# Smaller steps and another load order in a four-part transformer block on eight cores

### Which function is being tuned?

```python
def reference(x, cond, ...):                      # x: (32, 32, 256)
    x = x + attn(cond_layer(x, cond))             # two small layers, 16 heads of 16
    return x + ffn(cond2_layer(x, cond))          # large layer, 16 heads of 128; then ternary FFN

cond_layer:  scale, shift = split(emb @ W_emb + b_emb)
             xn = rms_norm(x) * g * (1 + scale) + shift
             q, k, v = xn @ W_qkv;  q, k = rms_norm(q), rms_norm(k)
             o = softmax(q k^T / 4) v;             return o + o @ W_out
attn:        q, k, v = x @ w_qkv.T + b;  o = causal_softmax(q k^T / 4) v;  return o @ w_out.T + b_out
cond2_layer: shift1, scale1, gate1, shift2, scale2, gate2 = split(emb @ ada_w + ada_b)
             x1 = layer_norm(x) * (1 + scale1) + shift1
             x  = x + gate1 * (attention(x1 @ qkv_w + qkv_b) @ out_w + out_b)
             x2 = layer_norm(x) * (1 + scale2) + shift2
             return x + gate2 * (gelu(x2 @ ffn_w1 + b1) @ ffn_w2 + b2)
ffn:         xq = int8 steps of rms_norm(x) * w;   wq = ternary steps of w / mean(|w|)
             gate, up = split(xq @ wq_gate_up);    h = relu(gate)^2 * up
             return int8_steps(h) @ wq_down
```

### What was edited?

Weights of the keys get loads of their own ahead of those of queries and values, in both small layers. In the causal layer the `ada` products are cut into quarters and placed in other gaps, one of the four value copies goes from ScalarE to VectorE, and the input and bias parts of `y2` stand ahead of `head_out(2)`, in banks of their own per half. Statistics, `xmod`, the turn and the copies to `xmT` go in two halves, the second copy on VectorE; group 0's keys and the first two blocks of the feed-forward begin on the first half. Group 1's weights are loaded ahead of gate and up, `wdn` behind group 2's. The size sums of gate and up are made beside group 1, that of `wdn` beside group 2. Two zero matmuls are added at the start; five are gone (one ahead of `o2T`, two ahead of group 0, two ahead of the feed-forward).

```diff
-            ("in_w_qkv1_k0", w_qkv1[:, 0, :], a["w_qkv1"][0]),
-            ("in_w_qkv1_k1", w_qkv1[:, 1, :], a["w_qkv1"][1]),
-            ("in_w_qkv2", w_qkv2[:, :, :], a["w_qkv2"]),
+            ("in_w_k1", w_qkv1[:, K1, :, :], a["w_k1"]),
+            ("in_w_qv1", w_qkv1[:, Q1:V1 + 1, :, :], a["w_qv1"]),
             ("in_w1_fold", w1_fold[:, :, :], a["w1_fold"]),
+            ("in_w_k2", w_qkv2[:, K1, :, :], a["w_k2"]),
             ("in_w1_apply", w1_apply[:, :, :], a["w1_apply"]),
+            ("in_w_qv2", w_qkv2[:, Q1:V1 + 1, :, :], a["w_qv2"]),
...
             ("in_w_qkv_g0", w_qkv[0][:, :, :, :], a["w_qkv"][0]),
+            ("in_w_qkv_g1", w_qkv[1][:, :, :, :], a["w_qkv"][1]),
             ("in_wgu", wgu[:, :, :], a["w_gate_up"]),
-            ("in_wdn", wdn[:, :, :], a["w_down"]),
-            ("in_w_qkv_g1", w_qkv[1][:, :, :, :], a["w_qkv"][1]),
             ("in_w_out0", w_out[:, 0:H // 2, :], a["w_out"][0]),
             ("in_w_qkv_g2", w_qkv[2][:, :, :, :], a["w_qkv"][2]),
+            ("in_wdn", wdn[:, :, :], a["w_down"]),
...
-            keep_warm(5, 7)
+            keep_warm(7, 7)
...
-            ada(0, 0)
+            ada(0, 0, 1)
             turn(1)
-            keep_warm(1, 1)
+            ada(0, 1, 2)
...
+            ada(0, 2, 3)
             pe.wait_ge(sem("qT_kept2"), 1)
             pe.wait_ge(sem("kT_kept2"), 2)
             scores(2)
...
-            ada(0, 1).then_inc(sem("mod_made0"), 1)
+            ada(0, 3, 4).then_inc(sem("mod_made0"), 1)
+
+            loaded(pe, "in_rows")
+            pe.wait_ge(sem("shifted2"), 1)
+            for c in range(2):
+                mm(y2_ps[c], xT[:, c, :], ident[:, :], start=True, stop=False)
+                mm(y2_ps[c], ones[0:1, :], b_out[0:1, COLS[c]], start=False, stop=False)
             head_out(2)
-            ada(2, 0).then_inc(sem("mod_made_scale2"), 1)
+            ada(2, 0, 1)
             turn(2)
-            loaded(pe, "in_rows")
-            pe.wait_ge(sem("mod_kept0"), 1)
-            for k in range(KD):
-                mm(y2_ps[:, k * P:(k + 1) * P], xT[:, k, :], ident[:, :], start=(k == 0), stop=False)
-            mm(y2_ps, ones[0:1, :], b_out[0:1, :], start=False, stop=False)
+            ada(2, 1, 2).then_inc(sem("mod_made_scale2"), 1)
             loaded(pe, "in_w_out2")
             pe.wait_ge(sem("oT_kept2"), 1)
-            for r in range(KD):
-                last = mm(y2_ps, oT[:, r, :], w_out2[:, r, :], start=False, stop=(r == KD - 1))
-            last.then_inc(sem("x1_made"), 1)
+            for c in range(2):
+                for r in range(KD):
+                    last = mm(y2_ps[c], oT[:, r, :], w_out2[:, r, COLS[c]], start=False, stop=(r == KD - 1))
+                last.then_inc(sem("x1_made"), 1)
...
+                if g == 0:
+                    for k in range(KD):
+                        pe.wait_ge(sem(f"xmT_kept1_{k}"), 1)
+                        for h in range(HG):
+                            last = mm(kh_ps[0][:, h * N:(h + 1) * N], w_qkv[0][:, k, 1, h * DH:(h + 1) * DH], xmT[:, k, :],
+                                      start=(k == 0 and h == 0), stop=(k == KD - 1 and h == HG - 1))
...
             feature_major(1)
-            keep_warm(2, 7)
...
             feature_major(2)
-            keep_warm(2, 7)
             loaded(pe, "in_w_ff1")
+            pe.wait_ge(sem("xmT_kept2_0"), 1)
+            forward(0, 0)
+            forward(1, 0)
+            pe.wait_ge(sem("xmT_kept2_1"), 1)
...
-                fill_values(2, j * B // 2, (j + 1) * B // 2)
+                fill_values(2, j, 2 * j + 1)
...
-                if g == 0:
+                if g == 1:
                     loaded(act, "in_wgu")
                     for k in range(KD):
                         weight_size(k, wgu[:, k, :])
+                if g == 2:
+                    loaded(act, "in_wdn")
+                    weight_size(KD, wdn[:, :, :])
...
+                    if l == 2 and j == 0:
+                        dve.wait_ge(sem("v_made2"), 1)
+                        seq = slice((B - 1) * T, B * T)
+                        V.tensor_copy(vblk[1][seq, :, B - 1, 0:HD], heads(v_ps[1][seq, :])).then_inc(sem("vblk_made2"), 1)
...
+                for cols in COLS:
+                    V.scalar_tensor_tensor(xmod[:, cols], xm[:, cols], rstd[:, n - 1:n], shift[:, cols], ALU.mult, ALU.add
+                                           ).then_inc(sem(f"xmod_made{n}"), 1)
+            def keep_xmT(n, k):
+                dve.wait_ge(sem(f"xmT_made{n}"), k + 1)
+                V.tensor_copy(xmT[:, k, :], xmT_ps[n][k]).then_inc(sem(f"xmT_kept{n}_{k}"), 1)
```

More of the change, by code:

```diff
@@ L63 @@
     "pack1": (P, N1), "pack3": (P, N3), "rows": (P, NR),
-    "w_emb": (2, P, KD, D), "w_qkv1": (KD, P, 3 * D), "w1_fold": (P, KD, D), "w1_apply": (P, KD, D), "w_qkv2": (P, KD, 3 * D), "w_out2": (P, KD, D),
+    "w_emb": (2, P, KD, D), "w_k1": (P, KD, D), "w_qv1": (P, 2, KD, D), "w1_fold": (P, KD, D), "w1_apply": (P, KD, D), "w_k2": (P, KD, D), "w_qv2": (P, 2, KD, D), "w_out2": (P, KD, D),
     "ada_w": (NA, P, KD, ADA), "w_gate_up": (P, KD, 2 * F), "w_down": (P, KB, D),
@@ L94, in build @@
         qkv_b, ffn_b1 = (part(pack3, AT3, n) for n in ("qkv_b", "ffn_b1"))
-        w_emb, w_qkv1, w_qkv2 = sb("w_emb", [P, 2, KD, D]), sb("w_qkv1", [P, KD, 3 * D]), sb("w_qkv2", [P, KD, 3 * D])
+        w_emb, w_qkv1, w_qkv2 = sb("w_emb", [P, 2, KD, D]), sb("w_qkv1", [P, 3, KD, D]), sb("w_qkv2", [P, 3, KD, D])
         w1_fold, w1_apply = sb("w1_fold", [P, KD, D]), sb("w1_apply", [P, KD, D])
@@ L132, in build @@
         hm, hi = sb("hm", [P, HG]), sb("hi", [P, HG])
-        w_fold = w_qkv1
-        hT = w_qkv1[:, :, :].rearrange("p k n -> p (k n)")[:, 0:KF * N].rearrange("p (k n) -> p k n", k=KF)
+        K1, Q1, V1 = range(3)
+        w_fold = w_qkv1[:, K1, :, :]
+        qkv1_room = w_qkv1[:, :, :, :].rearrange("p c k n -> p (c k n)")
+        hT = qkv1_room[:, 0:KF * N].rearrange("p (k n) -> p k n", k=KF)
         xc = sb("xc", [P, D])
@@ L146, in build @@
         wsum, wstat = sb("wsum", [P, 3]), sb("wstat", [P, 6])
-        qkv1_room = w_qkv1[:, :, :].rearrange("p k n -> p (k n)")
         sizes_room = [qkv1_room.bitcast(BF16)[:, 0:2 * F], qkv1_room.bitcast(BF16)[:, 2 * F:4 * F],
                       emb_room.bitcast(BF16)[:, 0:KB * D].rearrange("p (k n) -> p k n", k=KB)]
-        qkv2_room = w_qkv2[:, :, :].rearrange("p k n -> p (k n)")
+        qkv2_room = w_qkv2[:, :, :, :].rearrange("p c k n -> p (c k n)")
         rg, hid = qkv2_room[:, 0:F], qkv2_room[:, F:2 * F]
@@ L174, in build @@
         oT_ps, o2T_ps = bank(3, B, 2, T, cols=B * 2 * T), bank(2, KD, N, cols=KD * N)
-        y2_ps = bank(0, cols=D)
+        y2_ps, y2_all = [bank(4, cols=P), bank(5, cols=P)], ps[:, 4:6, 0:P]
         K_COLS, Q_COLS, V_COLS = slice(D, 2 * D), slice(0, D), slice(2 * D, 3 * D)
@@ L179, in build @@
         ada_ps, gate2_ps = [bank(0), bank(3), bank(2)], bank(6, cols=D)
-        xmT_ps = {1: bank(4, cols=D), 2: bank(5, cols=D)}
+        xmT_ps = {1: [bank(6, cols=N), bank(7, cols=N)], 2: [bank(5, cols=N), bank(4, cols=N)]}
         kh_ps, qh_ps = [bank(0), bank(2)], [bank(1), bank(3)]
@@ L328, in _, with ada @@
             keep_warm(2, 7)
+            loaded(pe, "in_w_k1")
             for k in range(KD):
-                loaded(pe, f"in_w_qkv1_k{k}")
                 pe.wait_ge(sem("xn_made"), k + 1)
-                last = mm(k_ps, xn[:, k, :], w_qkv1[:, k, K_COLS], start=(k == 0), stop=(k == KD - 1))
+                last = mm(k_ps, xn[:, k, :], w_qkv1[:, K1, k, :], start=(k == 0), stop=(k == KD - 1))
             last.then_inc(sem("qk_made"), 1)
[L334 to L340, removed]
-                loaded(pe, f"in_ada{c}")
-                return accumulate(gate2_ps if c == 2 and part else ada_ps[c][:, cols], [(cond_rep[:, k, :], ada_w[:, c, k, cols]) for k in range(KD)])
+            loaded(pe, "in_w_qv1")
+            accumulate(q_ps, [(xn[:, k, :], w_qkv1[:, Q1, k, :]) for k in range(KD)]).then_inc(sem("qk_made"), 1)
+            accumulate(v_ps[0], [(xn[:, k, :], w_qkv1[:, V1, k, :]) for k in range(KD)]).then_inc(sem("v_made1"), 1)
+            def ada(c, first, end):
+                loaded(pe, f"in_ada{c}")
+                for q in range(first, end, 2 if (end - first) % 2 == 0 else 1):
+                    n = 2 * P if (end - first) % 2 == 0 else P
+                    cols = slice(q * P, q * P + n)
+                    dst = gate2_ps if c == 2 and q >= 2 else ada_ps[c][:, cols]
+                    last = accumulate(dst, [(cond_rep[:, k, :], ada_w[:, c, k, cols]) for k in range(KD)])
+                return last
             def fold(rr):
-                accumulate(bank(FOLD_BANKS[rr], cols=D), [(w1_fold[:, k, rr * P:(rr + 1) * P], w_qkv2[:, k, K_COLS]) for k in range(KD)]
+                accumulate(bank(FOLD_BANKS[rr], cols=D), [(w1_fold[:, k, rr * P:(rr + 1) * P], w_qkv2[:, K1, k, :]) for k in range(KD)]
                            ).then_inc(sem("fold_made"), 1)
@@ L398, in _ @@
```

(148 more changed lines are left out.)

### What does the profiler show before the change?

How to read it: one execution, slowest core, us unless ns; L and a number is a source line. 1 busy time by engine, 2 the same in 40 slices (tenths; PEclk the granted TensorE clock), 3 DMA queues, 4 the chain that set the end, 5 groups by cost and what they waited for, 6 DMA issues and landing times.

```text
span 97.1 us, 2079 instructions; the slowest of 8 cores (94.9 to 97.1 us)
## 1 busy us (share of the span) xinstructions
PE 87.9 (90%) x830; PEld 65.7 (68%) x830; DVE 57.2 (59%) x154; ACT 32.9 (34%) x82; POOL 13.0 (13%) x37
## 2 busy tenths in 40 slices
PE   5898989988949989979999999999998999989970
PEld 2485738677836859479589959976873999435450
DVE  0755287513854470264559697178687996866960
ACT  5120385204450134996031321403006782205000
POOL 3775044030000023000000000000000900000000
PEclk9999999999999999999999999999999998888886
DMA  2999999999999999999999998100000000000001
GB/s 52 159 305 283 302 336 328 338 292 363 340 308 338 316 332 329 310 356 337 324 321 297 364 321 300 74 0 0 0 0 0 7 0 0 0 0 0 3 0 54
DMA packets 3753, 18.91 MB, mean 195 GB/s; under 512 B 544, under 2 KB 928, under 8 KB 2464
## 3 DMA queue, kind: packets, MB, share of 16 engines
q1 hardware_dynamic: 3600, 18.72, 60.6%
q10 hardware_dynamic: 144, 0.07, 0.2%
HBM read 18.65 MB, written 0.13 MB: 193 GB/s over the span
## 4 chain that ended last, share of the span: by engine, by line
PE 48%; DMA 32%; SPq 10%; DVE 5%; issue 2%; ACT 1%; DVEq 0%
DMA w_qkv_g<-in_w_qkv 32%; PE ps L305 23%; SPq L240 10%; PE ps L311 8%; PE ps L513 6%; PE ps L573 4%; PE ps L502 3%; PE ps L492 1%; PE ps L522 1%; PE ps L598 1%; DVE xg L974 1%; DVE stats L981 1%; DVE w_emb L972 1%; DVE xmod L857 1%; PE ps L452 0%
## 5 line engine op out<-in xcount | busy, mean ns | idle before, releaser
L311 PE MATMUL ps<-warm 128*128 128x512 bf16 x54 | 16.4, 444 | 1.1 <-POOL warm L249 1.1
L305 PE MATMUL ps<-xmT,w_qkv_g 128*128 128x128 f32 x128 | 15.2, 277 | 0.6 <-DMA w_qkv_g<-in_w_qkv 0.5
L305 PEld LDWEIGHTS ps<-xmT,w_qkv_g 128*128 128x128 f32 x128 | 14.7, 192 | 1.2 <-DMA w_qkv_g<-in_w_qkv 0.7
L311 PEld LDWEIGHTS ps<-warm 128*128 128x128 bf16 x54 | 5.8, 109 | 7.1 <-issue 4.8
L873 DVE TENSOR_TENSOR qh<-ps,pack 128x512 f32<-128x512 f32 x4 | 2.8, 692 | 8.3 <-PE ps L305 5.9
L305 PE MATMUL ps<-w_qkv_g,xmT 128*128 128x512 f32 x16 | 7.6, 599 | 0.0
L686 ACT ACTIVATE kh<-ps,pack 128x128 f32<-128x128 f32 x16 | 4.6, 368 | 8.2 <-PE ps L305 8.2
L305 PE MATMUL ps<-ada_w,cond_rep 128*128 128x256 f32 x24 | 6.2, 388 | 0.0
L294 POOL TENSOR_TENSOR xc<-mod,rows 128x256 f32<-128x256 f32 x1 | 1.4, 1376 | 33.6 <-DVE mod L822 33.6
L513 PE MATMUL ps<-w_out,aT 128*128 128x256 f32 x24 | 5.9, 388 | 0.0
L513 PEld LDWEIGHTS ps<-w_out,aT 128*128 128x128 f32 x24 | 4.4, 190 | 1.0 <-issue 0.5
(11 more groups left out here) (179 smaller groups left out, 150.2 us busy)
## 6 DMA issues: line engine op xcount, KB each, us to landing
w_qkv_g<-in_w_qkv SPq DMA_DIRECT2D x4, 1536.0 KB, 31.9
w_out<-in_w_out SPq DMA_DIRECT2D x2, 1024.0 KB, 34.4
w_ff<-in_w_ff SPq DMA_DIRECT2D x2, 1024.0 KB, 41.7
ada_w<-in_ada_w SPq DMA_DIRECT2D x3, 512.0 KB, 15.1
wgu<-in_w_gate_up SPq DMA_DIRECT2D x1, 1408.0 KB, 23.2
rows<-in_rows SPq DMA_DIRECT2D x1, 1280.0 KB, 14.1
w_qkv<-in_w_qkv SPq DMA_DIRECT2D x2, 384.0 KB, 6.8
w_qkv<-in_w_qkv SPq DMA_DIRECT2D x1, 768.0 KB, 8.8
```

Source lines behind the costliest of these rows:

```text
L305: last = mm(dst, w, m, start=(k == 0), stop=(k == len(pairs) - 1))
L311: mm(ps[:, b, :], warm[:, :], warm[:, :].unsqueeze(1).broadcast_to([P, 4, P]), start=True, stop=True)
```

### What were the times without the change?

| what | before |
|---|---|
| median of 3 runs | 98.88 us (98.47 to 99.14) |
| the profiled execution's own time | 98.82 us |
| its span, slowest core (core 1) | 97.1 us |
| spans of cores 0 to 7 | 97.0, 97.1, 95.1, 95.6, 95.1, 95.6, 94.9, 95.4 us |
| TensorE busy | 87.9 us, 90% of the span |
| VectorE, ScalarE, GpSimd busy | 57.2, 32.9, 13.0 us |
| TensorE busy from 42.2 to 59.6 us | 17.4 of 17.4 us |
| the chain's DMA piece | group 1's weights, ends at 42.15 us |
| `y2`: input part and bias part on TensorE | 0.71 us at 30.43, 0.69 us at 31.07 |
| ScalarE's copies of values, second layer | 0.79 us at 26.04, 0.80 us at 27.30 |
| VectorE's stats, TensorE's turn | `stats1` 0.43 us at 32.93, `xmod` 0.49 us at 34.25 |

### What did the forecast say?

TensorE, busy 90% of the span, was taken to set the end; first layer 0.5, way into the large stage 2.2, group 1's weights 0.5 and second turn 0.5 summed to 3.7 us, so 95.2 us, range 93.5 to 96.8.

### Faster or slower?

Change in run time: -1.4%.

| | before | after |
|---|---|---|
| median of 12 runs | 99.03 us | 97.88 us |
| ratio after to before | | 0.9859 (95%: 0.9829 to 0.9888) |
| spans of cores 0 to 7 in the profiled run | 97.0, 97.1, 95.1, 95.6, 95.1, 95.6, 94.9, 95.4 us | 95.4, 95.6, 93.8, 95.7, 95.7, 96.5, 95.4, 94.0 us |

The change made the kernel faster by 1.4%, where 3.7 us were forecast. The ratio is taken over runs in the faster of two states alone (about 1.4 us); the medians of all 12 runs lie 1.15 us apart. On this chip the cores that ended last, in both kernels, also ran at a granted clock near 0.81 from about 79 us to the end. From the feed-forward to the end the slowest core took 22.3 us before and 22.1 us after, so this stretch makes little difference between the two.

The account below looks back on a forecast made before the run.

Parts of the forecast that it names:

- together 2.2 us: Way into the large stage, second layer's values to group 0: filled wait, earlier output projection and halved work save 2.2 us.
- 0.4 us forecast: Ahead of the second layer's values: a value copy leaves ScalarE, so head_out starts about 0.4 us earlier.
- 0.95 us were forecast: Output projection: follows the turn with only a quarter of `ada` between, saving about 0.95 us more.
- 0.9 us were forecast: Between `y2` and group 0: halved statistics, `xmod`, turn and copy, and earlier keys save about 0.9 of 2.9 us.
- The first layer: First layer's start: 0.5 us gained by the wait that goes and the shorter quarter ahead of the first turn.
- forecast wait of 0.37 us: First layer: a 0.37 us wait ended by the weights' second half goes, as keys are a third of those bytes.
- Group 1's weights: Large stage, group 1: its weights no longer come last, so 0.55 us of waiting goes.
- Group 2's weights: Large stage, group 2: its weights land some 2 us earlier than before and should come just in time.
- The second turn and its copy: Ahead of the feed-forward: turn and copy, 0.45 and 0.44 us, overlap by halves, as does `xmod`, saving 0.5 us.
- size sums: Beside groups 1 and 2: they cost nothing, as ScalarE is idle there.
- The strongest rival: Group 0 and feed-forward: without zero matmuls TensorE's clock falls, adding near 5.8 us, ending at 101 us; no separate chance given.

### Why was the prediction wrong?

The change was forecast to save 3.7 us and to end at 95.2 us; it saved 1.4% and ended at 97.88 us. The direction was right, the size was not.

**The main cause.** The gain was eaten by TensorE's own instruction stream. Its instructions arrive by DMA in blocks, and ahead of the 700th instruction in the trace stands the edge of a block. In the kernel before, TensorE came to this instruction 3.1 to 4.7 us after the packet with the block had ended. The change brought it there only 0.1 to 0.5 us after the packet's end, and TensorE goes on no sooner than about 1.3 us after it. So all eight cores stand still for 0.91 to 1.18 us in the middle of the second turn of heads, and on some of them the clock then falls to its lower level for some microseconds, which costs another 1.2 to 1.5 us there. With the zero matmuls ahead of the first scores cut into 106 more instructions and no other edit, which moves the edge elsewhere, TensorE came to the edge 3.1 to 4.2 us after the packet's end, the pause was gone on every core, the clock no longer fell there, and the kernel went from 0.9952 to 0.972 of the kernel before on the same chip: 2.3 us, of which 0.3 us lie ahead of the first scores. That the packet comes late because weights fill the DMA queue is likely, but no run took the weights away.

**The step that failed** is the term of "together 2.2 us" for the way into the large layer: the values' product, the output projection and group 0 would come earlier because waits and work moved off the path. Each move was real: the wait ahead of the second values went, and the stretch from the first scores to the second layer's values became 0.45 us shorter (0.4 us forecast). But from the first scores to group 0 the changed kernel needs 21.39 us on the mean of the cores, and the kernel before 21.19 us: nothing was left. The prediction counted engines and loads and took it that an instruction is always there when its engine is free; the pause and the clock behind it, which it had at nothing, cost 1.7 us of this stretch on the mean.

**What was mis-sized beside it.** With the edge moved by the 106 instructions, the same stretch takes 19.71 us, so the term is worth 1.48 us and not 2.2 us. The output projection follows the second values in 2.82 us instead of 3.55 us, 0.73 us less, where 0.95 us were forecast. From there to group 0 it takes 3.70 us instead of 4.00 us, where 0.9 us were forecast: the 1.89 us of `ada(1)` end on TensorE at the very moment at which the first half of `xmod` is ready, and a half of 128 columns doesn't cost half (copy to `xmT` 0.30 us against 0.44 us whole).

**The first layer** gained more than the 0.5 us forecast: the first scores start at 14.04 us instead of 15.00 us on the mean. Both edits have a part in it. With the two loads swapped back the scores started at 15.01 us, and with five zero matmuls instead of seven, which the prediction had booked as a cost, 0.39 us later. The forecast wait of 0.37 us ahead of the keys was read on the slowest core; in the kernel before six of the eight cores have no such wait, and there the products of the embedding were slow instead (2.62 to 3.30 us over all cores before, 1.95 to 2.27 us after). The slowest core itself gained nothing here: its first scores came at 14.51 us before and, on another core, at 14.80 us after, because the products of queries and values waited 1.47 us for their load.

**Group 1's weights** were forecast at 0.55 us. That wait was read on the slowest core of the profile; on six of the eight cores the stage took 5.87 or 5.88 us and held no such wait, against 6.50 us on that core. The mean fell by 0.13 us. Group 2's weights came in time, as forecast. **The second turn and its copy**, in halves, ahead of the feed-forward, were forecast at 0.5 us and gave 0.24 us. The second product for the size sums and the work beside it cost 0.2 us between group 1 and the second turn, where nothing was booked.

**The strongest rival**, that TensorE's clock falls before group 0 and the feed-forward because zero matmuls were taken out, was half right. The clock did fall ahead of group 0 on some cores, but not for that reason: without the pause it stayed at 1.0 there on every core with the same ones missing, and ahead of the feed-forward it fell on none.

### What carries over to other kernels?

When a change brings an engine with thousands of instructions forward, look for "issue" gaps without a releaser in the middle of a run of equal instructions, at the same instruction on every core: here that was code arriving late, and the number of instructions ahead decided where it hit. What helped was to move the edge by cutting filler work into more instructions. No run gives a rule for the right place, and a move can harm: 80 more instructions ahead of the kernel before made two pauses where there had been none. So try a placement, and compare when the packet ends with when the engine comes to the edge. Compare stages over all cores, not on the slowest alone: a wait that only that core has is no gain for the rest.

### What did the runs show of the hardware?

Two pauses that 80 more instructions made in the kernel before lie 256 TensorE instructions apart, behind 443 and 699 of them; the changed kernel pauses behind 699. Each fetch is one packet of about 16 KB (7 packets, 0.11 MB), and on the slowest core of the changed kernel the packet travelled between 28.8 and 30.0 us and TensorE went on at 31.37 us. The Trainium skill ("Runtime: NRT & Kernel Launch", section "Instruction fetch mechanics") says that instructions are refilled in blocks of 16 KiB, 256 instructions; the trace agrees with both numbers. The Trainium skill also calls the cost of crossing such an edge mostly hidden; while weights filled the DMA queue the runs measured 0.27 to 2.73 us where a pause came, and there the measurement decides. In the changed kernel the packet started 4.6 to 5.0 us behind the edge 256 instructions earlier, and 8.2 to 9.9 us behind it for the second pause that 80 more instructions made; what sets this delay stays open.

After pauses of 1.05 to 2.73 us TensorE came back on some cores with a granted clock of 0.5 (1.2 GHz); on others it stayed at 1.0 after pauses of up to 1.85 us. What decides it stays open. And zero matmuls can be cheaper than none: with seven of them at the start the sixteen passes behind them took 1.95 to 2.35 us over the cores of two runs, with five 2.02 to 3.62 us.
